# A style-modulated layer and an eight-expert MoE block: the first search's digit table in PSUM, batch 7's row stores and the copy of x later in their queues, more unread products

**Trace summary.** The page is one execution under the profiler, slowest core; times in us unless marked ns, Lnnn a source line. Parts: engine busy times, 40 slices in busy tenths (PEclk is TensorE's granted clock), DMA queues, the critical chain, the costliest instruction groups (busy, mean ns, idle before and its releaser), DMA issues.

```text
span 1478.0 us, 18792 instructions
## 1 busy us (share of the span) xinstructions
PE 1461.0 (99%) x6585; PEld 1199.3 (81%) x6585; DVE 962.0 (65%) x1638; ACT 727.6 (49%) x991; POOL 421.0 (28%) x384
## 2 busy tenths in 40 slices
PE   9998999999999999999999999999999999999998
PEld 7786688888888888888888888888888888888887
DVE  5667768577647774777556764776556764777543
ACT  7775344564445443554436443554445443554442
POOL 1005121443223522353223512352223422030003
PEclk9997999999999999999999999999999999999999
DMA  7975853864264642755254733664265725451114
GB/s 250 242 197 147 316 151 102 212 100 92 42 143 72 136 56 59 134 89 99 33 153 62 132 57 86 114 110 77 46 138 69 134 44 109 106 114 58 51 43 58
DMA packets 168973, 163.85 MB, mean 111 GB/s; under 512 B 111776, under 2 KB 112544, under 8 KB 167856
## 3 DMA queue, kind: packets, MB, share of 16 engines
q1 hardware_dynamic: 147568, 120.20, 37.8%
q0 software_dynamic: 21168, 42.44, 13.5%
q10 hardware_dynamic: 144, 0.01, 0.0%
HBM read 113.16 MB, written 33.77 MB: 99 GB/s over the span
## 4 chain that ended last, share of the span: by engine, by line
PE 96%; DMA 2%; DVE 1%; issue 1%; ACT 0%; POOL 0%; SPq 0%; POOLq 0%; DVEq 0%; ACTq 0%
PE Pt L2054 21%; PE BBt L2054 20%; PE BBt L1994 18%; PE Pt L1994 18%; PE BBt L1730 5%; PE Pt L1938 5%; PE BBt L1983 5%; DMA W1R<-in_W 1%; PE Pt L1772 1%; PE BBt L1751 1%; PE BBt L2065 1%; PE BBt L1967 0%; DMA AWT<-in_affWT 0%; DMA XR<-y_rows,idx 0%; DVE OB L1231 0%
## 5 line engine op out<-in xcount | busy, mean ns | idle before, releaser
L638 POOL DMA_INDIRECT slots<-VS,slot x192 | 205.5, 1070 | 458.2 <-DVE BBt L1506 144.7
L2054 PE MATMUL Pt<-RG 128*128 128x512 f32 x1176 | 283.6, 389 | 0.0
L2054 PE MATMUL BBt<-RG 128*128 128x512 f32 x1170 | 281.8, 390 | 0.0
L1994 PE MATMUL BBt<-XT,RG 128*128 128x512 f32 x1176 | 280.3, 389 | 0.0
L1994 PE MATMUL Pt<-XT,RG 128*128 128x512 f32 x1176 | 279.1, 389 | 0.0
L1994 PEld LDWEIGHTS BBt<-XT,RG 128*128 128x128 f32 x1176 | 220.6, 188 | 46.1
L2054 PEld LDWEIGHTS Pt<-RG 128*128 128x128 f32 x1176 | 220.5, 188 | 46.2
L1994 PEld LDWEIGHTS Pt<-XT,RG 128*128 128x128 f32 x1176 | 220.8, 188 | 45.8
L2054 PEld LDWEIGHTS BBt<-RG 128*128 128x128 f32 x1170 | 219.1, 188 | 47.6 <-issue 2.3
L1518 DVE TENSOR_TENSOR RG<-RAW,RG 128x512 fp32r<-128x512 f32 x98 | 67.9, 693 | 163.9 <-ACT RG L966 163.9
L966 ACT ACTIVATE RG<-RAW 128x512 fp32r<-128x512 f32 x98 | 61.8, 631 | 228.6 <-PE BBt L2054 228.6
(11 more groups left out here) (310 smaller groups left out, 1805.3 us busy)
## 6 DMA issues: line engine op xcount, KB each, us to landing
RAW<-in_W SPq DMA_DIRECT2D x224, 256.0 KB, 4.6
W1R<-in_W SPq DMA_DIRECT2D x32, 256.0 KB, 3.5
W2R<-in_W SPq DMA_DIRECT2D x32, 256.0 KB, 4.6
y_rows<-XR SPq DMA_DIRECT2D x32, 256.0 KB, 2.6
XB<-in_xT SPq DMA_DIRECT2D x7, 1024.0 KB, 5.6
slots<-VS,slot POOLq DMA_INDIRECT x192, 4.5
B<-in_b SPq DMA_DIRECT2D x8, 256.0 KB, 7.7
WTraw<-in_WT SPq DMA_DIRECT2D x4, 256.0 KB, 5.4
```

Source lines behind the costliest of these rows:

```text
L638: eng.indirect_dma_start(tab_d[e - 2][:, :], bass.IndirectOffsetOnAxis(slot[:, t, e:e + 1], 0), VS[:, t, e, :], None, bounds_check=K - 1, ...
L1994: last = mm((Pt, BBt)[g % 2][:, bank, :], wslot(g)[:, a, w, 128 * k:128 * k + 128], XT[:, b, d, k, :], start=(begins and k == 0 and m == 0 ...
L2054: last = mm((Pt, BBt)[t // 4][:, t % 4, :], hslot(j)[:, a, hcol(t):hcol(t) + 128], wk(jj)[:, d, :], start=(j == 0 and m == 0), stop=(j == ...
```

**Old kernel.**

- median of 3 runs: 1480.34 us (1479.77 to 1481.17)
- the profiled execution: 1479.76 us
- its span, first to last instruction: 1478.0 us
- TensorE busy: 1461.0 us, 99% of the span
- VectorE, ScalarE, GpSimd busy: 962.0, 727.6 and 421.0 us
- granted TensorE clock, mean: 0.991

**Reference program.**

```python
styles = w @ (affine_w * gain).T + affine_b
dcoefs = rsqrt(sum((weight * styles) ** 2, axis=2) + 1e-08)
y = clip(einsum('blc,oc->blo', x * styles, weight) * dcoefs + bias, -256, 256)
scores = softmax(y.reshape(4096, 512) @ Wr)            # 4096 x 8
G, idx = top_k(scores.T, 1024)                         # per expert
h = gelu(einsum('ekd,edh->ekh', y[idx], W1) + b1)
X_e = einsum('ekh,ehd->ekd', h, W2) + b2
out = x + zeros(4096, 512).at[idx].add(G * X_e)
```

**Modification.** Four edits:

1. In round `b == 5` of the first stage DVE copies the digit table `XT8` into 80 unused columns of the PSUM bank `TB` (`XT8P`), once `s_l1` tells that ACT has read the bank. The ten rounds of the first search read the table from there; the second search reads it from SBUF as before.
2. SP issues batch 7's four transposes behind the loads of its loop's round 5, and batch 7's four stores behind those of round 6, in place of ahead of that loop.
3. POOL issues the copies of x when 6, 8, 14 and 16 blocks `A` are done, one at a time, in place of after 1, 3, 5 and 7.
4. `busy_rows` gets 5, 5 and 2 in place of 2, 2 and 1.

```diff
+        XT8P = TB[:, 256:336].bitcast(i32).rearrange("p (r j) -> p r j", r=10)
...
-            y_rows(NB - 1)
-            y_store(NB - 1)
-
...
                 load_w2(i)
+                if i == 5:
+                    y_rows(NB - 1)
+                if i == 6:
+                    y_store(NB - 1)
...
             for c in range(4):
                 eng.wait_ge(s_A, c + 1)
                 gate_gather(c)
-                if c % 2 == 0:
-                    x_copy(c // 2)
-            for q in (2, 3):
-                eng.wait_ge(s_A, 2 * q + 1)
+            for q in (0, 1):
+                eng.wait_ge(s_A, 2 * q + 6)
                 x_copy(q)
...
                 eng.wait_ge(s_A, c + 7)
                 gate_gather(c)
+            for q in (2, 3):
+                eng.wait_ge(s_A, 2 * q + 10)
+                x_copy(q)
...
+                if b == 5:
+                    eng.wait_ge(s_l1, 1)
+                    link(eng.tensor_scalar(XT8P, XT8[:, :, :], 0, None, ALU.logical_shift_left))
...
-                eng.tensor_tensor(CN, now.bitcast(i32).broadcast_to([128, 8]), XT8[:, r - 1, :],
+                eng.tensor_tensor(CN, now.bitcast(i32).broadcast_to([128, 8]), (XT8 if k else XT8P)[:, r - 1, :],
                                   ALU.bitwise_xor).then_inc(s_v, 1)
...
-            busy_rows(2)
+            busy_rows(5)
             replicate(1)
             to_rows()
-            busy_rows(2)
+            busy_rows(5)
             turn(0)
             total(1, 1)
-            busy_rows(1)
+            busy_rows(2)
             turn(1)
```

**Forecast.** PE was taken as the bound, busy 1461.0 of 1478.0 us, leaving its idling and half clock to win. Front 4.0 plus stall 4.9 made 8.9 us: 1471.4 us against the median, range 1469.5 to 1475.0.

**After the run.** New time over old: 0.9936, so faster.

The changed kernel took 1470.32 us (median of 4 runs, 1470.08 to 1470.50), the kernel before 1480.56 beside it (4 runs, 1479.77 to 1481.17): a ratio of 0.9936, 95% interval 0.9924 to 0.9948, which is 7.7 to 11.3 us. The profiled execution took 1470.08 us, with a span of 1468.2; that is 9.8 less of span than before.

A forecast was written before the change was run, and what follows sets the result against it.

The forecast's parts named there:

- Where the time is: All the change touches lies before 172 us; a gain there moves everything behind it, where PE is gapless at full clock.
- The copies, 4.9 us: Copies of x issued later leave the weight loads of 146 to 157 us alone; stall and half clock go, 4.9 us.
- the stall: At 164 us PE stood still 3.25 us behind a late weight load, then ran `A(5)` at half clock, 4.48 us.
- The table: First search: reading the table from PSUM ends three long L1233 that coincide with POOL's L671; the rounds lose 2.0 us.
- The product in `ranks0`: DVE's step after the first search, two SBUF inputs: assumed to wait for L671, leaving DVE 1.4 us of 2.0.
- The list, 1.2 us: `lists0`, after the first search, starts at 126.0 in place of 127.05, held by ACT's L991; list 1.2 us earlier.
- The gathers: Without batch 7's transposes and stores beside them the four gathers land in 4 us, before 3.9 to 6.4.
- The clock back at 131 to 133: Longer groups of unread products fill PE's idling around the turns; full clock returns near 131 to 133, before at 141.0.
- The alternative at half clock: Rival: clock stays at half until the blocks; the front gains 1.7 us in place of 4.0, 1473.7 us, 23%.
- The front, 4.0 us in all: From first search to the 36 products of `A_pair`: these start at 137.7 in place of 141.73, gain 4.0 us.
- The sum: Front 4.0 plus stall 4.9 gives 8.9 us: 1470.9 from the profiled execution, 1471.4 against the median; chance 60%.
- The rival of SP's queue: Slow transposes, 18.8 us in place of 6.28, delay weight loads 8 and 9 on SP's queue: 1489.4 us, 4%.

The follow-up runs named there:

- o1: The kernel before with the digits' table in PSUM as its only change: 1478.91 us, ratio 0.9998.
- o4: The kernel before with only the unread products changed, 5, 5 and 2 in place of 2, 2 and 1: 1478.67 us, ratio 0.9994.
- e4: The changed kernel with its first two copies of x both issued after block 6, back to back: 1470.77 us, ratio 0.9940.
- e2: The changed kernel with ACT's four lower planes of batch 7 moved behind the product L994 that the list waits for: 1470.14 us, ratio 0.9931.
- u4: The changed kernel with 2, 2 and 1 unread products in place of 5, 5 and 2: 1473.20 us, ratio 0.9956.
- u3: The changed kernel with the copies of x back at their early place among the gathers: 1499.26 us, ratio 1.0097.
- o2: The kernel before with only batch 7's transposes and stores moved behind the first weight loads: 1509.00 us, ratio 1.0201.
- e1: The changed kernel with its first copy of x issued after block 3, just before batch 7's transposes: 1470.11 us, ratio 0.9928.
- e3: The changed kernel with e2's edit and eight more unread products in the first search and ahead of the ranks and the list: 1471.13 us, ratio 0.9934.

**Why the prediction was right, step by step.**

- **Where the time is** held: everything was won before 172 us, and behind it PE went on without a gap at full clock.
- **The copies, 4.9 us:** 5.1 in the changed kernel and 5.3 alone, against the one profile of the kernel before that the 4.9 was read from; against those of o1 and o4 it would be 2.4 to 2.7. That the stall goes is shown, that it is worth 4.9 us in a typical run is not. That the new place costs nothing held too, and e4 shows it with room to spare. That the two copies' being in flight together was the cause did not hold up in full: together but later they cost nothing. It takes the early place as well.
- **The table:** L1239 (before: L1233) took 0.16 us in every round, also under POOL's L673 (before: L671), as the timelines of DVE and POOL show:

```profile
117.81 0.16 DVE L1239 TENSOR_TENSOR OB<-OB,Pt 128x8 int32<-128x8 int32 x1
```

```profile
117.04 1.27 POOL L673 TENSOR_TENSOR YL<-YT,YH 128x512 fp32r<-128x512 f32 x1 [0.75 <-ACT YH L767]
...
120.93 1.27 POOL L673 TENSOR_TENSOR YL<-YT,YH 128x512 fp32r<-128x512 f32 x1 [0.74 <-ACT YH L767]
```

- The product in `ranks0` with both inputs in SBUF was let wait for L673, and did: 0.84 us, to 122.28, where the same instruction of the second search takes 0.23.

```profile
121.44 0.84 DVE L1258 TENSOR_TENSOR OB<-OB 128x64 f32<-128x64 f32 x1
...
169.35 0.23 DVE L1258 TENSOR_TENSOR OB<-OB 128x64 f32<-128x64 f32 x1
```

- **The list, 1.2 us:** 1.14. ACT's product L994 held it, as said. e2 shows that this hold could be taken away.
- **The gathers:** sized at 3.9 us for the first, it took 3.5. The first turn came 0.3 us earlier than written, the start set aside.
- **The clock back at 131 to 133:** at 130.1, slightly earlier than that, and by the unread products (u4). The alternative at half clock was priced at 2.3 us more, it costs 2.9.
- **The front, 4.0 us in all:** 4.1. The parts undone one by one cost 1.2, 1.7 and 2.9 to `A(2)`, 5.8 together: each is worth more once the others are there.
- **The sum:** 8.9 forecast, 9.2 measured by the trace plus 0.56 at the start, which the change does not touch. It is off by the gathers and the stall, a few tenths each; since the stall was forecast from and measured against the same execution of the kernel before, and varies from one to the next, part of this closeness is luck.
- **The rival of SP's queue** was the right mechanism with the wrong handle. It was priced for a factor on 6.28 us and given 4%, from how the issue went with little in flight. What decides the factor is how many copies of x are in flight: one gives 11.2 us and costs nothing, the early ones 25.0 and more, and the kernel is then slower than before (u3, o2). Its price was too high: for an issue of 18.8 us it had PE idle for 14.8 in two waits, and u3 idled for 11.5 in one wait with an issue of 25.0. The prediction treated moving the rows and moving the copies as independent terms. They are not: the rows' new place is safe only because the copies left it. That the issue kept to 5.8 us was forecast from a row with little in flight, and the prediction does not say that this hangs on the copies' being moved too. In so far it was luck.

**What to carry to other kernels.**

A change of several parts can hold one that is ruinous by itself: for each transfer that is moved, look at what else is in flight at its new place, and at what is queued behind its issue, before adding the parts up. An engine's idle time ahead of a chain of short, late steps can be filled with unread work so that the clock is up when the chain arrives, but the filling pays only if the steps then do come on time. And where several gains lie on one chain, undo them one at a time as well as doing them alone: alone, two of the four here showed nothing, and one a loss.

**What the runs showed of the hardware.**

- The issue of the same four DMA transposes on SP's queue took 5.8 to 6.9 us with no copy of x in flight on POOL's queue, 11.2 with one (e1), and 25.0 (u3) and 41.2 (o2) with several.
- The granted clock fell from full to half while PE was busy without a gap, behind products of 8 and 16 columns (e3), and the products of 512 columns that followed did not raise it at once: it came back some 14 us later. In o4 it was up for some 3 us and fell again in a wait of 1.5 us, the second of two.
- A DVE product with one input in SBUF and one in PSUM was not delayed by POOL's product on SBUF (0.16 us); with two inputs in SBUF it was, up to 1.23 us.
